# Attention of a one-core transformer kernel: another order of instructions in the first and the middle turns

**Profiler page.** How to read it: one execution, slowest core, us unless ns; L and a number is a source line. 1 busy time by engine, 2 the same in 40 slices (tenths; PEclk the granted TensorE clock), 3 DMA queues, 4 the chain that set the end, 5 groups by cost and what they waited for, 6 DMA issues and landing times. The chain is left out here.

```text
span 1930.1 us, 32190 instructions
## 1 busy us (share of the span) xinstructions
PE 1792.5 (93%) x11318; PEld 1087.1 (56%) x11318; DVE 1140.8 (59%) x1428; ACT 977.0 (51%) x1894; POOL 776.9 (40%) x1086
## 2 busy tenths in 40 slices
PE   6878999999999999999999775999999999999996
PEld 5733333333333333333333464888888888888885
DVE  5578778787877868778787465333333333333336
ACT  6614566666666666566666771333333333333334
POOL 5643325354343544434443631333333333333324
PEclk9979999999999999999999996999999999999998
DMA  6656256383563825639233472226244562536343
GB/s 199 206 118 123 77 123 146 98 165 107 107 153 88 183 90 111 142 88 179 95 102 102 178 287 76 67 69 205 69 141 136 201 205 69 186 84 201 90 111 93
DMA packets 115010, 254.32 MB, mean 132 GB/s; under 512 B 13454, under 2 KB 64532, under 8 KB 110740
## 3 DMA queue, kind: packets, MB, share of 16 engines
q1 hardware_dynamic: 92140, 205.70, 37.9%
q0 software_dynamic: 22720, 46.58, 10.0%
HBM read 167.17 MB, written 85.07 MB: 131 GB/s over the span
## 5 line engine op out<-in xcount | busy, mean ns | idle before, releaser
L834 ACT ACTIVATE at_probs<-at_ps_s 128x512 f32<-128x512 f32 (+3 forms) x1280 | 595.9, 536 | 378.7 <-PE at_ps_s L779 216.0
L859 DVE TENSOR_REDUCE at_mx<-at_ps_m 128x2 f32<-128x1024 f32 (+3 forms) x640 | 658.8, 1062 | 151.0 <-PE at_ps_m L735 84.9
L1427 PE MATMUL mx_ps_xz<-w_buf,mx_h_hi 128*128 x1420 | 454.4, 401 | 2.6 <-DVE mx_h_lo L1563 2.6
L779 PE MATMUL at_ps_s<-at_q,at_k 108*128 108x512 bf16 (+3 forms) x1280 | 372.9, 359 | 24.9 <-DVE at_q L877 15.3
L735 PE MATMUL at_ps_m<-at_k,at_q 96*128 96x512 bf16 (+3 forms) x1280 | 364.0, 357 | 22.9 <-DVE at_mx L859 15.2
L797 PE MATMUL at_ps_o<-at_probs,at_v 128*32 128x512 f32 (+3 forms) x2560 | 305.6, 550 | 3.4 <-ACT at_o_t L842 1.2
L779 PEld LDWEIGHTS at_ps_s<-at_q,at_k 108*128 108x128 bf16 x1280 | 107.8, 98 | 352.8 <-ACT at_probs L834 241.3
L1427 PEld LDWEIGHTS mx_ps_xz<-w_buf,mx_h_hi 128*128 128x128 f32 x1420 | 258.1, 189 | 55.5 <-issue 3.2
L1427 PE MATMUL mx_ps_xz<-w_buf,mx_h_lo 128*128 x710 | 283.1, 399 | 0.0
L1582 DVE TENSOR_TENSOR mx_a_lo<-mx_ps_ho,mx_a_hi 128x512 fp32r<-128x512 f32 x71 | 49.1, 692 | 316.7 <-ACT mx_a_hi L1544 316.7
L735 PEld LDWEIGHTS at_ps_m<-at_k,at_q 96*128 96x128 bf16 x1280 | 115.6, 100 | 129.4 <-DVE at_mx L859 40.7
(11 more groups left out here) (207 smaller groups left out, 2373.5 us busy)
## 6 DMA issues: line engine op xcount, KB each, us to landing
wexp<-ex_out SPq DMA_DIRECT2D x96, 512.0 KB, 2.9
w_buf<-wexp SPq DMA_DIRECT2D x32, 1536.0 KB, 12.7
ex_raw<-win_t SPq DMA_DIRECT2D x80, 256.0 KB, 7.3
ex_taps<-taps_t SPq DMA_DIRECT2D x64, 256.0 KB, 5.3
qk_parts<-pj_part SPq DMA_DIRECT2D x32, 384.0 KB, 3.0
at_q<-qk_parts SPq DMA_DIRECT2D x42, 256.0 KB, 9.9
at_k<-qk_parts SPq DMA_DIRECT2D x42, 256.0 KB, 10.3
sb_res<-x SPq DMA_DIRECT2D x8, 512.0 KB, 7.3
```

The costliest lines, as they stand in the source:

```text
L779: ins = pe.matmul(ps_s[:, s % S_BANKS, 0:width], kb[b][0:S_ROWS, h, u * P:(u + 1) * P], qb[b][0:S_ROWS, h, q0:q0 + width], start=True, sto ...
L834: act.activation(probs[:, unit % 2, h, 0:width], ps_s[:, s % S_BANKS, 0:width], ACT.Exp, scale=SCORE_SCALE).then_inc(exped, 1)
L859: dve.tensor_reduce(mx[:, q % 2, qt, 2 * pair:2 * pair + 2, ch], ps_m[:, slot, :, 0:width], AX.X, ALU.max).then_inc(slot_read, 1)
L1427: ins = pe.matmul(out, a[:, h[0], h[1]], z, start=first and k == 0, stop=last and k == 2)
```

**Timings so far.**

- time, median of 3: 1934.08 us (1930.55 to 1934.96)
- profiled execution, its own time: 1932.13 us
- its span: 1930.1 us
- TensorE busy: 1792.5 us (93%)
- VectorE busy: 1140.8 us (59%)
- ScalarE busy: 977.0 us (51%)
- GpSimd busy: 776.9 us (40%)
- mean granted TensorE clock: 0.968

**Reference program.**

```
q, k, v = einsum('bse,hed->bhsd', layernorm(x), Wq / Wk / Wv)
scores = q @ k^T / sqrt(16), causal
x = x + softmax(scores) @ v            # attention
x = x + ffn(layernorm(x)); x = x + experts(layernorm(x)); x = x + ffn(layernorm(x))
```

**Change tried.** In the first turn, a tile that has steps of the max stream puts two of its slot steps behind the second score, and the product with the values moves behind the fourth score. The two middle turns get their order from a planner at build time, which keeps a clock for each engine with fixed costs, and picks at each step what waits least, then by fixed ranks. The last turn's order is the one before. The instructions are the same, and each engine's code for a step is untouched.

```diff
--- before.py
+++ after.py
@@ -515,7 +515,145 @@
     return with_lifts(max_stream()[:lead])
 
 
+def score_width(q, u):
+
+    return 512 - max(u - 4 * q, 0) * P
+
+
+def max_width(step):
+
+    _, b, q, qt, pair, ch = step
+    return (qt + 1) * P if ch == q else 512
+
+
+HANDOVER = 0.1
+PE_COST = {"score": 0.01, "mask": 0.06, "lift": 0.25, "turn": 0.5}
+DVE_COST = {"max": 0.15, "lift": 0.43, "negate": 0.3, "place": 1.04, "turn": 0.78, "add": 0.68}
+
+
+class Plan:
+
+
+
+    def __init__(self, first, final):
+        self.blocks, self.order = attention_blocks(), []
+        self.units = [(b, q, u) for b, q in self.blocks for u in range(4 * (q + 1))]
+        lead, stream = FIRST_LEAD if first else LEAD, max_stream()
+        self.stream = with_lifts(stream[lead:] + ([] if final else stream[:LEAD]))
+        self.steps = sum(o[0] == "max" for o in self.stream)
+        self.extra = NORM_AHEAD if final else {}
+        self.pe = self.act = self.dve = self.cut = self.copied = self.row_free = 0.0
+        self.exp, self.value, self.slot, self.placed = [], [], [0.0, 0.0], {}
+        self.made, self.turns = 0, []
+        through = 0
+        for b, q in self.blocks:
+            through += 8 * (q + 1)
+            if through <= lead:
+                self.placed[b, q] = 0.0
+
+    def choices(self):
+
+        out, s, v, n = [], len(self.exp), len(self.value), len(self.units)
+        if s < GRP * n:
+            x, h = divmod(s, GRP)
+            block = self.units[x][:2]
+            if v >= x - 1 and block in self.placed:
+                free = self.exp[s - 3] if s >= 3 else 0.0
+                out.append(("score", max(free, self.placed[block]) + HANDOVER))
+        if v < n and s >= GRP * (v + 1):
+            ready = self.exp[GRP * v + 3]
+            out.append(("value", max(ready, self.copied if self.units[v][2] == 0 else 0.0) + HANDOVER))
+        if self.turns:
+            out.append(("turn", max(self.slot[-2], self.copied) + HANDOVER))
+        if self.stream:
+            kind = self.stream[0][0]
+            if kind == "lift":
+                out.append(("lift", max(self.slot[-2], self.cut) + HANDOVER))
+            elif self.made - self.due() < 6 or s == GRP * n or not out:
+                out.append(("max", self.slot[-2] + HANDOVER))
+        return out
+
+    def due(self):
+        return self.steps * len(self.exp) / (GRP * len(self.units))
+
+    def rank(self, choice):
+        kind, ready = choice
+        wait = round(max(ready - self.pe, 0.0) / 0.2)
+        if kind == "score":
+            return wait, 0.0 if self.act < self.pe else 3.0
+        if kind in ("max", "lift"):
+            ahead = self.made - self.due()
+            return wait, (1.0 if self.dve - self.pe < 1.0 else 4.0) + (1.5 if ahead > 4 else -1.5 if ahead < -4 else 0.0)
+        return wait, 1.2 if kind == "turn" else 2.0
+
+    def score(self):
+        x, h = divmod(len(self.exp), GRP)
+        b, q, u = self.units[x]
+        width = score_width(q, u)
+        self.pe += width / 2400 + PE_COST["score"] + (PE_COST["mask"] if u >= 4 * q else 0.0)
+        begin = max(self.act, self.pe + HANDOVER, self.value[x - 2] + HANDOVER if x >= 2 and h == 0 else 0.0)
+        self.act = begin + 0.12 + width * 0.00077
+        self.exp.append(self.act)
+        self.order.append(("score", b, q, u, h))
+        if h == GRP - 1:
+            self.order += self.extra.get(x, [])
+
+    def products(self):
+        v = len(self.value)
+        b, q, u = self.units[v]
+        self.pe += score_width(q, u) / 512
+        self.value.append(self.pe)
+        self.order.append(("value", b, q, u))
+        if u == 4 * q + 3:
+            self.order.append(("copy", b, q))
+            self.act = self.copied = max(self.act, self.pe + HANDOVER) + 0.55
+            self.turns.append((b, q))
+
+    def slot_step(self, kind):
+        step = ("turn",) + self.turns.pop(0) if kind == "turn" else self.stream.pop(0)
+        self.order.append(step)
+        if kind == "max":
+            width = max_width(step)
+            self.pe += 2 * (width / 2400 + 0.005) + (2 * PE_COST["mask"] if step[5] == step[2] else 0.0)
+            self.dve = max(self.dve, self.pe + HANDOVER) + DVE_COST["max"] + 2 * width * 0.00105
+            self.made += 1
+        else:
+            self.pe += PE_COST[kind]
+            self.dve = max(self.dve, self.pe + HANDOVER, self.row_free if kind == "lift" else 0.0) + DVE_COST[kind]
+        self.slot.append(self.dve)
+        if kind == "turn":
+            self.order.append(("add",) + step[1:])
+            self.dve += DVE_COST["add"]
+
+    def no_slot(self):
+
+        while self.stream and self.stream[0][0] in ("negate", "place"):
+            step = self.stream.pop(0)
+            self.order.append(step)
+            self.dve += DVE_COST[step[0]]
+            if step[0] == "negate":
+                self.cut = self.dve + 1.1
+            else:
+                self.row_free = self.placed[step[1:3]] = self.dve
+
+    def run(self):
+        self.no_slot()
+        while len(self.value) < len(self.units) or self.stream or self.turns:
+            kind, ready = min(self.choices(), key=self.rank)
+            self.pe = max(self.pe, ready)
+            if kind == "score":
+                self.score()
+            elif kind == "value":
+                self.products()
+            else:
+                self.slot_step(kind)
+            self.no_slot()
+        return self.order
+
+
 def attention_order(first, final):
+    if not first and not final:
+        return Plan(first, final).run()
 
 
 
@@ -546,20 +684,37 @@
             mine.append(stream[at])
             made += stream[at][0] == "max"
             at += 1
-        cut = 1
-        before = 2 if mine else 3
-        order += [("score", b, q, u, h) for h in range(before)] + mine[:cut]
-        if x:
-            order.append(("value",) + tiles[x - 1])
-        order += [("score", b, q, u, h) for h in range(before, GRP)]
-        if x and tiles[x - 1][:2] != tiles[x][:2]:
-            order.append(("copy",) + tiles[x - 1][:2])
-        turn = x > 1 and tiles[x - 2][:2] != tiles[x - 1][:2]
-        if turn:
-            order.append(("turn",) + tiles[x - 2][:2])
-        order += mine[cut:]
-        if turn:
-            order.append(("add",) + tiles[x - 2][:2])
+        if first:
+            turn = x > 1 and tiles[x - 2][:2] != tiles[x - 1][:2]
+            before, cut = (2, 2) if mine else (3, 0)
+            while cut < len(mine) and sum(m[0] in ("max", "lift") for m in mine[:cut]) < 2:
+                cut += 1
+            order += [("score", b, q, u, h) for h in range(before)] + mine[:cut]
+            late = [("score", b, q, u, h) for h in range(before, GRP)]
+            if turn:
+                late.append(("turn",) + tiles[x - 2][:2])
+            value = [("value",) + tiles[x - 1]] if x else []
+            order += late + value if mine else value + late
+            if x and tiles[x - 1][:2] != tiles[x][:2]:
+                order.append(("copy",) + tiles[x - 1][:2])
+            order += mine[cut:]
+            if turn:
+                order.append(("add",) + tiles[x - 2][:2])
+        else:
+            cut = 1
+            before = 2 if mine else 3
+            order += [("score", b, q, u, h) for h in range(before)] + mine[:cut]
+            if x:
+                order.append(("value",) + tiles[x - 1])
+            order += [("score", b, q, u, h) for h in range(before, GRP)]
+            if x and tiles[x - 1][:2] != tiles[x][:2]:
+                order.append(("copy",) + tiles[x - 1][:2])
+            turn = x > 1 and tiles[x - 2][:2] != tiles[x - 1][:2]
+            if turn:
+                order.append(("turn",) + tiles[x - 2][:2])
+            order += mine[cut:]
+            if turn:
+                order.append(("add",) + tiles[x - 2][:2])
         if final and x in NORM_AHEAD:
             order += NORM_AHEAD[x]
     order += [("value",) + tiles[-1], ("copy",) + tiles[-1][:2], ("turn",) + tiles[-1][:2], ("add",) + tiles[-1][:2]]
```

**After the run.** Faster: a run takes 0.68% less time than it did.

| | before | after |
|---|---|---|
| time, median | 1931.96 us (6 runs) | 1919.51 us (6 runs, 1918.23 to 1923.09) |
| ratio | | 0.9932, 95% interval 0.992 to 0.9944 |
| profiled execution, its span | 1930.1 us | 1920.0 us |
| TensorE / VectorE / ScalarE busy | 1792.5 / 1140.8 / 977.0 us | 1786.6 / 1144.4 / 989.4 us |
| mean granted TensorE clock | 0.968 | 0.974 |

The account below looks back on a forecast made before the run. The prediction took TensorE to bound the stage. It took 14 us off the two middle turns and 1 us off the first: 1934 - 15 = 1919, given as 1920 us, with 1907 to 1937 us eight times in ten.

Parts of the forecast that it names:

- TensorE bounds the stage, and attention's saving reaches the end: Middle turns: TensorE busy 226.78 and 225.87 of 235 us; nothing changes after attention, so the saving reaches the end.
- The loss is idle time at the start of the long blocks, and the clock that falls with it: Two middle turns: TensorE loses 17.3 us idle and an estimated 12 us by clock, mostly where long blocks start.
- I take half: 14 us: Two middle turns: the planner's order saves 14 us of the 29 us lost; part of the waits for maxima stays.
- I take 1 us: First turn, TensorE idle 20.7 of 261 us: the new order saves 1 us, since the wait for maxima stays.
- The other side, 0.2 us on 20 tiles of a turn: Middle turns: steps arrive where VectorE or ScalarE isn't ready, 8 us over two turns, 1942 us; slower by over 0.2%: 0.17.

**Why the prediction was right in its time, and where its steps missed.**

The forecast of 1920 us, 0.7% faster, met the measured 1919.51 us. The main cause of the gain is that TensorE's clock falls less: its loss by the granted clock (span x (1 - clock), mean over the runs) went from 67.2 to 52.4 us, 14.8 us (13.4 us against another group of runs of the kernel before), while the part at full clock (span x clock) stayed at 1864 and 1866 us. The control shows that it is a cause: with the old order and every wait for placed maxima still in the code, throwaway matmuls that only kept TensorE busy before the long blocks took the kernel to 0.9943 (0.993 to 0.9956) of its time, against 0.9932 (0.992 to 0.9944) for the change.

- *TensorE bounds the stage, and attention's saving reaches the end.* Right. No other engine was busy for more than 188 of a middle turn's 235 us after the change either, and the last turn stayed at 227 us.
- *The loss is idle time at the start of the long blocks, and the clock that falls with it (17 and 12 us in two turns).* Right as a place. The waits for placed maxima (the block's scores wait until its row maxima are copied into the queries) fell from 6.6 to 1.4 us in the two middle turns. But idle time as a whole fell by 2.0 us only, and the clock loss by 8.6 us, from 12.0 to 3.4 us: most of the gain came from the clock, and the forecast had put the two in one sum. They don't simply add up: with the added matmuls alone all 12.0 us of clock loss went, and the two turns became 8.1 us shorter.
- *"I take half: 14 us" for the two middle turns.* This step was mis-sized: 6.4 us in the profiled pair, and 10.8 us (7.3 to 14.1) in the time of the kernel with the planner's order alone, whose profile had 7.2 us in these turns. What it missed is a new wait. In the planner's order the next group's first maxima come 14 us behind the last issue of their keys' loads, where it was 24 us, the loads take 15 us to land, where it was 12 us, and the keys are still on the way: 6.6 us in two waits, with a fall of the clock behind each. With the loads issued earlier, the middle turns went from 234.8 and 235.3 us to 230.4 us each, 15.6 us under before. So more than half of what the planner's order could give (15.6 us) was lost to a transfer that neither the planner's model nor the forecast looked at. The reasons that the forecast gave for keeping half, that the planner takes the copy of the maxima as too short and leaves out GpSimd's other work, hardly showed: 1.4 us of such waits were left.
- *"I take 1 us" for the first turn, as "the wait for maxima stays".* Mis-sized the other way: the new first turn alone was timed at 0.9968 (0.9946 to 0.9989), about 6 us (2 to 10). And the wait didn't stay as it was: behind the first copy the waits for placed maxima went from 2.62, 1.66 and 1.66 us to 2.42, 1.17 and 1.20 us in the profiled pair. With the added matmuls in both, the order is worth nothing that could be measured (0.9948 against 0.9943, each known to 0.0013), so its gain is taken to be clock again; the runs of the new first turn alone had a clock loss of 58.5 us against 67.2. How much of the 6 us is due to the order stays open: in the profile of that kernel 3.8 of 7.2 us lie in the middle turns, whose order was the old one. The fall at about 220 us came in all three profiles with the old order and no added matmuls, and in one of three with the new one; that it always comes less often is argued from these few.
- *The other side, 0.2 us on 20 tiles of a turn.* It didn't come about: all waits of TensorE that the view lists in the two middle turns, but those for placed maxima and for keys, fell from 9.4 to 5.2 us.

The two misses went opposite ways, 14 against 6 to 11 us and 1 against 6 us, so it is luck that the sum met the time better than its terms did. The Trainium skill, page "TensorE: Matmul & The Clock Gate", section "HAM oscillation — how this bites in real kernels", shows a kernel in which a wait for a DMA between bursts of matmuls, of about 3 to 5 us, lets the clock drop, so that the next burst starts slow. The traces agree: the granted clock was 1.00 in the 5 us in which the wait of 2.87 us for the keys began, and 0.66 in the 5 us in which it ended. Here it also fell with waits of 1.66 us.

One thing stays open: the earlier loads made the kernel of before faster too, 0.9975 (0.9963 to 0.9986), though no matmul of it waits for them. Its clock loss was 59.7 us against 67.2, so how often the clock falls moved by some us without a change of the order, and the 6 us of the first turn are not far above that.

**What to carry to other kernels.**

Where TensorE is the bound and its granted clock dips, price a wait by the fall behind it and not by its own length, and look at the clock in windows of a few us before reordering anything; a few throwaway matmuls in the wait show how much of the loss is clock (here 8.1 us of two turns). When an order is changed, look up when the transfers that it reads are issued and when they land: here the issue moved 8 us the other way. Before a difference of some us in one pair of profiles is explained, compare the same unchanged stretch in other runs: here two turns whose order had not changed came out 3.8 us shorter in another profile.

**What the runs showed of the hardware.**

- Waits of 1.66 to 2.6 us were enough for the granted clock to fall, but not each time: behind the wait of 1.66 us at 574 us it fell to 0.50 in the profile before, and behind the same wait of 1.66 us at 570.6 us, with the same order, it stayed at 1.00 in the kernel where only the first turn was new. In the changed kernel with earlier loads it fell at 218 us, behind a wait of 1.14 us that ended at 216.9 us; in the changed kernel it stayed at 1.00 behind the same wait of 1.14 us at 212.7 us.
- The fall is to half rate: 128-column matmuls went from 0.06 us start to start to 0.11 us. The Trainium skill, page "TensorE: Matmul & The Clock Gate", section "What's actually happening", knows two levels, 1.2 and 2.4 GHz; the traces agree, with windows at 0.50 and at 1.00, and the windows between them are those in which it changed.
- Throwaway matmuls cost less here than they saved: 14 of them a turn took 3.3 us of TensorE (7 in 1.67 us), and the two middle turns still were 8.1 us shorter.
